# Four-bit feed-forward stage: ScalarE takes the first token tile's silu ahead of the gated tile's rounding constant

### What is the reference?

```python
_GRID = jnp.array([0.0, 0.5, 1.0, 1.5, 2.0, 3.0, 4.0, 6.0])
_MID = jnp.array([0.25, 0.75, 1.25, 1.75, 2.5, 3.5, 5.0])

def fp4_quant_dequant(x):
    shape = x.shape
    xb = x.reshape(shape[:-1] + (shape[-1] // 16, 16))
    scale = jnp.maximum(jnp.max(jnp.abs(xb), axis=-1, keepdims=True) / 6.0, 1e-12)
    xn = xb / scale
    idx = jnp.searchsorted(_MID, jnp.abs(xn))
    return (_GRID[idx] * jnp.sign(xn) * scale).reshape(shape)

def fp4_linear(x, w):
    return jnp.einsum('bsk,nk->bsn', fp4_quant_dequant(x), fp4_quant_dequant(w))

gate = fp4_linear(x, w_gate)          # 256 -> 704
y = fp4_linear(x, w_up)               # 256 -> 704
h = jax.nn.silu(gate) * y
return fp4_linear(h, w_down)          # 704 -> 256

x = x + _L0_attn_ref(_layernorm(x), ...)
x = x + _L0_ffn_ref(_layernorm(x), w_gate, w_up, w_down)   # this stage
x = x + _L1_attn_ref(_layernorm(x), ...)
x = x + _L1_ffn_ref(_layernorm(x), ...)
```

### What was edited?

In ScalarE's order of a step, the silu of tile 0 (lag 5) and the rounding constant of the gated tile (`steps_h`, lag 6) change places. The instructions, their waits and their data stay the same; the order on the other engines stays the same.

```diff
-            pipeline(act, N, [(4, high_n), (7, high_h(0)), (3, steps_n), (6, steps_h), (5, gate(0)), (7, high_h(1)),
+            pipeline(act, N, [(4, high_n), (7, high_h(0)), (3, steps_n), (5, gate(0)), (6, steps_h), (7, high_h(1)),
                               (1, normalise), (5, gate(1))], SLOTS)
```

### What does the profiler show before the change?

One profiled execution on the slowest core, in us unless ns is written; L12 is line 12 of the kernel. 1 busy time (PEld: TensorE's weight loads), 2 busy tenths in 40 slices (PEclk: granted clock), 3 DMA queues, 4 the chain that ended last, 5 costly groups with the idle time before them and its releaser, 6 DMA issues.

```text
span 2492.0 us, 43786 instructions
## 1 busy us (share of the span) xinstructions
PE 2357.8 (95%) x16024; PEld 2181.9 (88%) x16024; DVE 1785.5 (72%) x3323; ACT 1292.4 (52%) x2027; POOL 701.8 (28%) x468
## 2 busy tenths in 40 slices
PE   7999995999999969999999999998999999999999
PEld 6999994899999968898988988987988998899998
DVE  5776766899999857566566565565788887877774
ACT  4445543444444325455464464454666765655554
POOL 1110102454444423023023023123334442311110
PEclk9999996999999979999999999996999999999999
DMA  5000000000000000000000000011000010000001
GB/s 183 0 0 0 0 1 20 1 0 0 0 0 1 1 17 1 18 4 13 17 4 13 13 5 16 13 40 51 26 18 25 17 50 28 1 26 26 25 25 34
DMA packets 43259, 45.69 MB, mean 18 GB/s; under 512 B 3120, under 2 KB 41904, under 8 KB 43184
## 3 DMA queue, kind: packets, MB, share of 16 engines
q1 hardware_dynamic: 43184, 44.69, 5.6%
HBM read 27.90 MB, written 16.78 MB: 18 GB/s over the span
## 4 chain that ended last, share of the span: by engine, by line
PE 51%; DVE 6%; issue 3%; ACT 2%; POOL 1%; DVEq 0%; ACTq 0%; POOLq 0%
PE m_ps_z L1848 12%; PE p_ps_a L1630 5%; PE p_ps_feat L279 4%; PE p_ps_a L1687 4%; PE p_ps_feat L281 3%; PE p_ps_feat L280 3%; PE m_ps_wide L279 3%; PE m_ps_wide L281 3%; PE m_ps_wide L280 3%; PE p_ps_a L1568 2%; PE p_ps_turn L1674 2%; PE m_ps_wide L1826 1%; PE m_ps_wide L1827 1%; PE m_ps_n L1809 1%; PE p_ps_b L279 1%
## 5 line engine op out<-in xcount | busy, mean ns | idle before, releaser
L1940 DVE TENSOR_TENSOR m_a_lo<-m_a,m_a_hi 128x512 fp32r<-128x512 f32 x256 | 201.8, 805 | 144.5 <-ACT m_a_hi L1900 141.1
L1848 PE MATMUL m_ps_z<-m_w_hi,m_a_hi 128*128 128x256 f32 x1024 | 290.7, 284 | 1.5 <-DVE m_a_lo L1940 0.9
L1848 PE MATMUL m_ps_z<-m_w_hi,m_a_lo 128*128 128x256 f32 x1024 | 288.0, 281 | 0.0
L1848 PEld LDWEIGHTS m_ps_z<-m_w_hi,m_a_hi 128*128 128x128 f32 x1024 | 192.3, 188 | 13.5 <-DVE d_w_lo L2457 1.8
L1848 PEld LDWEIGHTS m_ps_z<-m_w_hi,m_a_lo 128*128 128x128 f32 x1024 | 192.8, 188 | 0.0
L1896 ACT ACTIVATE m_a<-m_ps_wide,d_b,d_w_gain 128x512 f32<-128x512 f32 x128 | 99.8, 780 | 135.7 <-PE m_ps_wide L281 131.7
L1313 POOL TENSOR_TENSOR p_kf<-p_kf,p_k_shift 128x1024 f32<-128x1024 f32 x64 | 119.4, 1903 | 155.5 <-DVE p_k_shift L1448 155.5
L1848 PE MATMUL m_ps_z<-d_w_lo,m_a_hi 128*128 128x256 f32 x512 | 144.7, 283 | 0.0
L1848 PE MATMUL m_ps_z<-m_w_lo,m_a_hi 128*128 128x256 f32 x512 | 143.6, 280 | 0.0
L1630 PE MATMUL p_ps_a<-p_ctx_pair,p_kf 128*128 128x34 f32 x1024 | 130.1, 285 | 0.0
L1630 PEld LDWEIGHTS p_ps_a<-p_ctx_pair,p_kf 128*128 128x128 f32 x1024 | 129.5, 205 | 0.4
(11 more groups left out here) (350 smaller groups left out, 8019.0 us busy)
## 6 DMA issues: line engine op xcount, KB each, us to landing
residual<-in_x SPq DMA_DIRECT2D x8, 1024.0 KB, 11.8
attn<-p_attn SPq DMA_DIRECT2D x32, 256.0 KB, 2.2
m_attn<-attn SPq DMA_DIRECT2D x16, 512.0 KB, 3.8
out<-residual SPq DMA_DIRECT2D x16, 512.0 KB, 2.9
raw_weights<-in_d_q SPq DMA_DIRECT2D x2, 1024.0 KB, 7.2
m_attn<-in_d_scale SPq DMA_DIRECT2D x3, 512.0 KB, 4.1
raw_weights<-in_m_w1T SPq DMA_DIRECT2D x1, 1024.0 KB, 5.0
raw_weights<-in_m_w2T SPq DMA_DIRECT2D x1, 1024.0 KB, 8.4
```

Source lines behind the costliest of these rows:

```text
L1848: mm = pe.matmul(z, a, w[:, f, :], start=(f == 0 and k == 0 and j % 2 == 0), stop=(f == FC - 1 and k == 2), skip_group_check=True)
L1940: dve.tensor_tensor(self.a2[1][:, f, :], self.a[f % RING][:, :], self.a2[0][:, f, :].bitcast(F32), ALU.subtract).then_inc(self.a_lo, 1)
```

### How long did it take before?

| what | value |
|---|---|
| time, median of 3 runs | 2493.95 us (2488.51 to 2495.43) |
| the profiled execution: its time, its span | 2493.73 us, 2492.0 us |
| busy over the span: PE, DVE, ACT, POOL | 95%, 72%, 52%, 28% |
| first and last silu of the stage start at | 416.9 us, 882.0 us |
| busy from 600 to 660 us: PE, DVE, ACT, POOL | 56.64, 54.44, 25.78, 29.66 us |
| granted TensorE clock, share of full speed, 480 to 840 us | 1.00 |

### What was predicted before the run?

The prediction took a ring through VectorE, GpSimd and ScalarE as the bound, not one engine. Saving 0.5 us over 28 to 31 steps, taken as 15 us, gave 2479.0 us, range 2471.0 to 2490.0.

### Did it help?

New time over old: 0.9961, so close to no change.

| what | before | after |
|---|---|---|
| median | 2493.95 us | 2481.54 us (9 runs, 2478.76 to 2487.03) |
| ratio, 95% interval | | 0.9961 [0.9949, 0.9972] |
| profiled execution: its time, its span | 2493.73, 2492.0 us | 2483.12, 2481.4 us |
| last silu of the stage starts at | 882.0 us | 871.3 us |
| PE busy from 600 to 660 us | 56.64 us | 57.48 us |

The change took 12.4 us off the median, 0.50%; the ratio of all runs puts it at 0.39%, between 0.28% and 0.51%. In the profiled executions, 10.6 us apart, it lies in the stage: the first silu starts at 417.0 us after against 416.9 us before, and the first statistics of the next stage at 906.4 us against 917.7 us, 11.3 us earlier. From its first to its last statistics that next stage, which the change does not touch, took 643.4 us after and 640.0 us before, so a few us between two times need not come from an edit.

A forecast was written before the change was run, and what follows sets the result against it.

The forecast's parts named there:

- What bounds the stage: Four-bit stage: no engine alone, but a ring of VectorE, GpSimd and ScalarE work, bounds 32 steps of about 14.8 us.
- The silu fits the gap: In ScalarE's 1.91 us idle gap, silu 0 leaves some 0.7 us free and does not delay the constant.
- The danger named: Late first gate product makes silu 0 delay ScalarE's constant, up to 0.73 us a step, about 2510 us; slower: chance 0.05.
- How far up 1 comes forward: On TensorE, up 1 can start 0.6 to 0.7 us earlier, as it must follow VectorE's first multiplication.
- What that is worth in a step: Nearly all of VectorE's 0.54 us wait goes, leaving a ring of about 14.3 us: 0.5 us a step.
- the total: Four-bit stage: 0.5 us over 28 to 31 steps, 14 to 15.5 us, taken as 15 us off; later stages unchanged.

### Why the direction was right and the size of a step was not

**The main cause.** The kernel became faster by 12.4 us (2493.95 to 2481.54 us) because the silu of the first token tile, silu 0, no longer holds TensorE's second gate product (gate 1), and through it the second up product (up 1), for which VectorE waited ahead of its second multiplication, inside the ring that sets the length of a step. VectorE's waits for up 1 fell from 18.1 to 1.7 us, and most steps from 14.85 to 14.64 us. This is shown from both sides: with the new order kept and only the second gate product held until 2.22 us after the rounding constant's start, the kernel took 2497.88 us, 1.0025 of the kernel before; with silu 0 a further 0.69 us later than before, it took 2514.2 us, 1.0097.

**What bounds the stage: right.** The prediction took no single engine but a ring as the bound: VectorE's scales of h, GpSimd's division, ScalarE's constant, VectorE's rounding and multiplications. TensorE was busy 56.64 of 60 us, the highest share of all, and still had room: its share rose to 57.48 us.

**The silu fits the gap: right.** The prediction gave it 0.7 us of room ahead of the constant, of ScalarE's 1.91 us of idle time. After the change it takes 0.76 us, leaves 0.79 us, and the constant starts 0.03 us after GpSimd's end, in the step from 647 to 656 us. The danger named, a silu that pushes the constant back, did not come. The Trainium skill, PSUM — Partial Sum Buffer, section Engine vs sequencer instructions, calls ScalarE's queue strictly first in, first out; the trace before agrees, where ScalarE stood idle 1.91 us up to 639.68 us behind a constant whose data was missing, though the gate product had been complete since 638.33 us.

**How far up 1 comes forward: right.** Put at 0.6 to 0.7 us, because it must follow the first multiplication. Counted from that multiplication's start, it moved from 1.63 to 1.02 us, 0.61 us. So 0.84 us of TensorE's wait on the silu could not all become time; it returned as a wait of 0.61 us at up 1.

**What that is worth in a step: mis-sized, and this is the step that failed.** The prediction took the whole idle time of 0.54 us ahead of the second multiplication as TensorE's, expected a ring without idle time at 14.3 us, and so 0.5 us a step. Measured were 14.64 us, 0.21 us less than 14.85 us in most steps. Of the 0.54 us, 0.34 us stood under another wait that had ended earlier: at the end of the scales of n VectorE waits for its own reciprocal and then raises a semaphore for GpSimd. The row of the kernel before, with its 0.54 us, names only the wait that ended last. With this own wait and the raise taken away as well (GpSimd then waits for the count that the reciprocal itself raises), steps fell to the 14.33 us expected, and the time to 2475.12 us, 0.9937 of before against 0.9961; the same edit in the kernel before changed nothing, ratio 1.0006 [0.9997, 1.0015]. Between the starts of the two multiplications of a step lie 3.82 us before, 3.60 us after, and 3.30 us with the own wait gone: the same 0.2 and 0.3 us that the steps show.

**Why the total was still near.** The prediction said 15 us; the medians lie 12.4 us apart, and in the profiled executions the next stage starts 11.3 us earlier. There 26 steady steps gave 6.4 us where 0.5 us each would have been 13 us. The other steps, filling and draining the pipeline, gave more than 0.5 us each: 1.5 us up to the third rounding constant, and 3.3 us behind the 26 steady steps up to the next stage (847.82 to 917.7 us before, 839.85 to 906.4 us after). Two things are seen there. In the last steps no scales of n are left, so the own wait isn't there either, and the step falls by 0.58 us, from 14.90 to 14.32 us. And the second step is 14.53 us long after and 16.46 us before, where TensorE's granted clock was 0.50 for 3.3 us, behind an idle time of 2.23 us, and VectorE waited 2.17 us for up 1. Gate matmuls start 0.29 us apart in that stretch and 0.16 us at full clock, down matmuls 0.21 and 0.12 us; over the 13 matmuls from 448.04 to 451.38 us this makes about 1.5 us, an estimate from these rows, of the 1.93 us. After the change the clock was 1.00 in that step. In the first step both kernels have such a stretch, behind 4.37 us of idle time before and 5.93 us after, and that step is 0.46 us longer after. The prediction had no term for the clock. So a part of the near total is luck: a steady step was over-priced by a factor of two, and the filling and draining gave more than was put on them.

**How the row could have been read.** What is removable of an idle time is the distance to the second-latest thing that the instruction needs. Here VectorE's rows before showed the reciprocal starting at 647.22 us for 0.35 us, and the next instruction at 648.11 us; and the source has a wait on that reciprocal and a semaphore raised between the two. The trace of the kernel before also had a price for such a pair. The scales of h end in the same wait and raise, and its waits from 430 to 880 us say of the addition behind them:

```profile
DVE residual L978 <- DVE f_h_inv L185: 9.7, 28, 0.9
```

That is 0.35 us each, from 0.15 to 0.86 us. Behind the reciprocals of the weights, earlier in the same trace and with the same wait and raise, the gap is 0.15 us in seven of eight cases. A wait of VectorE on itself with no raise behind it cost little: the reciprocal starts 0.03 us after the operation that it waits for. The Trainium skill, VectorE: DVE Perf Modes, section The DRAIN you can't avoid, measured that a semaphore after each of eight VectorE copies costs nothing extra. The 0.03 us agree with that; a wait followed by a raise as an instruction of its own was not free here, and the measurement decides. Which of the parts costs the 0.34 us, the wait as an instruction of its own, the raise of the semaphore, or the following instruction's waits once they stand behind these two, was not taken apart: the experiment removed the first two together. Nor do the runs show why the pair costs 0.15 us in one place and up to 0.86 us in another.

### What carries over to other kernels?

In an order of work on one engine, put what another engine waits for into the gap ahead of an instruction whose data comes late, if the gap holds it; read both ends of the gap from the trace. Price the gain not by the idle time removed but by what the last waiter in the ring then waits for: the releaser named in a row hides every wait that ended just before it. A second wait that costs nothing now can become worth removing as soon as the first is gone (taking VectorE's wait on its own reciprocal out of the kernel before gave nothing, out of the changed kernel 0.24%), so try such edits again after each change.

### What did the runs show of the hardware?

Where VectorE waited on its own last operation and then raised a semaphore, it stood idle 0.34 us ahead of the second multiplication in most steps of the changed kernel, 0.15 to 0.86 us behind the scales of h and 0.15 us behind seven of the eight reciprocals of the weights; where only a wait stood between two operations, the gap was 0.03 us. In the scales of n, once the wait and the raise were gone, the multiplication also started 0.03 us after the reciprocal's end. While the pipeline filled, TensorE's granted clock was at 0.50 for 3.3 us after 2.23 us of idle time (kernel before), and for over 5 us after 4.37 us (kernel before) and after 5.93 us (changed kernel); from 480 to 840 us, with idle times of 0.94 us at most, it was 1.00.
